# Three gate/up columns computed inside self-attention's tail, the second half's down product awaited column by column, and the last latents' store awaited later

## The diff under test

`EARLY = 3` columns of the first half move from the feed-forward block into the tail of self-attention's TensorE program, between its last two steps. They use banks 4 to 7, 0 and 2, so the feed-forward's pairs now start with banks 4 to 7. In the down product the single wait for all 16 pairs of the second half becomes a wait ahead of every second column of its first bank. The wait for the last latents' store leaves the end of cross-attention: `lat_stored` becomes a signal of the whole kernel, awaited in `cross_out` by SyncE ahead of loading later latents and by VectorE ahead of its first write to `xn`.

```diff
+    def column(self, pe, banks, h, s, part):
+        bank = (4, 5, 0, 1)[s] + 2 * part
+        for k in range(JL):
+            ins = pe.matmul(banks[bank], self.gu[:, s, part, k * P:(k + 1) * P],
+                            self.x3[:, 4 * h:4 * h + 4, k, :], start=k == 0, stop=k == JL - 1)
+        ins.then_inc((self.gate_done, self.up_done)[part].sem, 1)
...
@@ cross_attention, SyncE
-                sp.wait_ge(lat_stored.sem, lat_stored.at(TURNS))
@@ cross_out, SyncE
                         sp.wait_ge(out_done.sem, out_done.at(t + 1))
+                        sp.wait_ge(lat_stored.sem, lat_stored.at(NT))
                         sp.dma_start(lat[u], latent_d[t + 2]).then_inc(lat_in[u].sem, 16)
@@ cross_out, VectorE
+                        dve.wait_ge(lat_stored.sem, lat_stored.at(NT))
                         for m in range(3):
@@ self_attention, TensorE
                 step(NT, 0, (False, True, True))
+                pe.wait_ge(early_in.x3_in[0].sem, early_in.x3_in[0].at(1))
+                pe.wait_ge(o_out.sem, o_out.at(2 * NT))
+                for s in range(EARLY):
+                    pe.wait_ge(early_in.gu_in[s].sem, early_in.gu_in[s].at(1))
+                    if s == 2:
+                        pe.wait_ge(q_out.sem, q_out.at(4 * NT))
+                        pe.wait_ge(x2_ready.sem, x2_ready.at(NT))
+                    for part in range(2):
+                        early_in.column(pe, banks, 0, s, part)
                 step(NT + 1, 1, (False, False, True))
@@ feed_forward, TensorE
-                for h in range(2):
-                    pe.wait_ge(x3_in[h].sem, x3_in[h].at(1))
-                    with pe.Fori(0, BLK // RING) as g:
-                        for s in range(RING):
...
+                def group(h, g, made=0):
+                    for s in range(made, RING):
+                        if s % 2 == 0:
+                            pe.wait_ge(silu_done.sem, silu_done.at(PH * h + 2 * g + s // 2 - 1))
+                            pe.wait_ge(prod_ready.sem, prod_ready.at(PH * h + 2 * g + s // 2 - 1))
+                        pe.wait_ge(gu_in[s].sem, gu_in[s].at(BLK // RING * h + g + 1))
+                        for part in range(2):
+                            early_in.column(pe, banks, h, s, part)
+                group(0, 0, EARLY)
+                with pe.Fori(1, BLK // RING) as g:
+                    group(0, g)
+                pe.wait_ge(x3_in[1].sem, x3_in[1].at(1))
+                with pe.Fori(0, BLK // RING) as g:
+                    group(1, g)
...
-                    if t % 4 == 0:
-                        pe.wait_ge(mt_ready.sem, mt_ready.at(PH * (h + 1)))
+                    if t == 0:
+                        pe.wait_ge(mt_ready.sem, mt_ready.at(PH))
                     if h > 0:
                         pe.wait_ge(res_ready.sem, res_ready.at(2 * (t - 3)))
                     for hf in range(2):
                         for j in range(BLK):
+                            if t == 4 and hf == 0 and j % 2 == 0:
+                                pe.wait_ge(mt_ready.sem, mt_ready.at(PH + j // 2 + 1))
```

More of the change, by code:

```diff
@@ L46 @@
 RING = 4
+EARLY = 3
 TH = N // 2
@@ L138, in __init__ @@
         self.x3_in = [Signal(nc, es, f"p5_x3_in{k}", 16) for k in range(2)]
+        self.gate_done, self.up_done = Signal(nc, es, "p5_gate_done"), Signal(nc, es, "p5_up_done")
+    def column(self, pe, banks, h, s, part):
[4 more added lines that the diff above has]
+        ins.then_inc((self.gate_done, self.up_done)[part].sem, 1)
     def load_weights(self, sp, n):
@@ L337, in perceiver_layer @@
         wo_in = Signal(nc, es, "wo_in", 16)
+        lat_stored = Signal(nc, es, "lat_stored", 16, 1)
         tern_in = Signal(nc, es, "tern_in", 48)
@@ L346, in perceiver_layer @@
             if phases >= 2:
-                cross_attention(nc, es, a, sb, psum, banks, ident, queries_d, end_d, latent_d, gate_up_q, big,
+                cross_attention(nc, es, a, sb, psum, banks, ident, queries_d, end_d, latent_d, gate_up_q, lat_stored, big,
                                 wo_in, first)
@@ L354, in perceiver_layer @@
                 cross_out(nc, es, a, sb, banks, identb, wmean, power, latent_d, x1_d, ternary_d, xq_t, xs,
-                          big, shared, wo_in, tern_in)
+                          big, shared, wo_in, tern_in, lat_stored)
                 if phases >= 4:
@@ L737, in _, with cross_attention @@
                     .then_inc(consts.sem, 1)
-def cross_attention(nc, es, a, sb, psum, banks, ident, queries_d, end_d, latent_d, gate_up_q, wo,
+def cross_attention(nc, es, a, sb, psum, banks, ident, queries_d, end_d, latent_d, gate_up_q, lat_stored, wo,
                     wo_in, first):
@@ L799, in cross_attention @@
         lat_done, lat_out = sig("lat_done"), sig("lat_out", ahead=2)
-        lat_stored = sig("lat_stored", 16, 1)
         amax_ready = sig("amax_ready")
@@ L1216, in cross_out @@
 def cross_out(nc, es, a, sb, banks, identb, wmean, power, latent_d, x1_d, ternary_d, xq_t, xs,
-              wo, shared, wo_in, tern_in):
+              wo, shared, wo_in, tern_in, lat_stored):
     st = ExitStack()
@@ L1970, in feed_forward @@
         x2_in = [sig(f"x2_in{h}", 16) for h in range(2)]
-        gate_done, up_done = sig("gate_done"), sig("up_done")
+        gate_done, up_done = early_in.gate_done, early_in.up_done
         silu_done = sig("silu_done", ahead=2)
@@ L1991, in gates @@
         def gates(q):
-            return psum[:, 4 * (q % 2):4 * (q % 2) + 2, :]
+            return psum[:, 4 - 4 * (q % 2):6 - 4 * (q % 2), :]
         def ups(q):
-            return psum[:, 4 * (q % 2) + 2:4 * (q % 2) + 4, :]
+            return psum[:, 6 - 4 * (q % 2):8 - 4 * (q % 2), :]
         def upper_halves(q):
```

## The computation

```python
x = x + xattn(layernorm(x), ctx)           # 16 heads over 257 keys, then @ Wo.T
x = x + attn(layernorm(x), wq, wk, wv, wo) # ternary weights, int8 activations
x = x + ffn(layernorm(x), w_gate, w_up, w_down)

def ffn(x, w_gate, w_up, w_down):          # 1024 -> 4096 -> 1024
    gate = q_act(x) @ q_w(w_gate).T        # block floating point, blocks of 32
    up   = q_act(x) @ q_w(w_up).T
    inter = silu(gate) * up
    return q_act(inter) @ q_w(w_down).T
```

## The kernel as it stood

| What | Value |
|---|---|
| median of 3 runs | 1604.96 us |
| profiled execution, its own time | 1601.71 us |
| its span | 1599.9 us |
| PE busy | 1357.6 us (85%) |
| DVE busy | 1217.6 us (76%) |
| gate/up matmuls, L2202 | 1024 in 223.65 us, 1251.69 to 1475.34 |
| down matmuls, L2220 | 256 from 1476.9, 256 from 1538.16 (58.01 us) |
| granted clock 1232 to 1235.1 / 1235.1 to 1246 / 1246 to 1251.6 | 0.87 / 0.71 / 0.50 |
| granted clock 1251.6 to 1256.8 / 1256.8 to 1262 | 0.51 / 1.00 |
| last two Wo loads, 1 MB each, issue to landing | 10.1 us (median) |
| first `in_down` load of the feed-forward, 1 MB, issue to landing | 7.4 us |
| DMA rate while its queues are full | about 400 GB/s |

### Profiler output for the unedited kernel

How to read it: one execution, slowest core, us unless ns; L and a number is a source line. 1 busy time by engine, 2 the same in 40 slices (tenths; PEclk the granted TensorE clock), 3 DMA queues, 4 the chain that set the end, 5 groups by cost and what they waited for, 6 DMA issues and landing times. The chain is left out here.

```text
span 1599.9 us, 21025 instructions
## 1 busy us (share of the span) xinstructions
PE 1357.6 (85%) x6454; PEld 805.2 (50%) x6472; DVE 1217.6 (76%) x1909; ACT 641.5 (40%) x1210; POOL 124.8 (8%) x88
## 2 busy tenths in 40 slices
PE   6999948778878778776999994789884799999989
PEld 6665445565646655653444442456552344444434
DVE  4999869999999999993588888178886466854951
ACT  2333346666666566661122222355543243232000
POOL 1001000000000000000000000100000000332730
PEclk9999978999999899988999997899997799999999
DMA  6999753644536536447355365201113466553110
GB/s 252 381 386 411 281 184 97 212 164 158 199 119 219 209 99 230 158 158 261 138 204 190 143 203 205 79 34 60 39 59 132 166 234 227 180 181 122 78 66 40
DMA packets 122685, 278.30 MB, mean 174 GB/s; under 512 B 11088, under 2 KB 39664, under 8 KB 119952
## 3 DMA queue, kind: packets, MB, share of 16 engines
q1 hardware_dynamic: 98448, 203.26, 36.3%
q10 hardware_dynamic: 24192, 74.46, 12.1%
HBM read 212.43 MB, written 58.75 MB: 169 GB/s over the span
## 5 line engine op out<-in xcount | busy, mean ns | idle before, releaser
L2202 PE MATMUL psum<-big 128*128 128x512 bf16 x1024 | 223.6, 382 | 4.0 <-DVEq L66 4.0
L1160 PE MATMUL psum<-at_t,kr 128*128 128x512 f32 x256 | 134.4, 673 | 42.0 <-ACT at_t L1043 42.0
L2202 PEld LDWEIGHTS psum<-big 128*128 128x128 bf16 x1024 | 100.7, 98 | 126.7 <-issue 7.6
L1141 PE MATMUL psum<-kr_t,qs 128*128 128x257 f32 x512 | 117.6, 382 | 7.0 <-ACT qs L1003 4.9
L1448 PE MATMUL psum<-big,shared 128*128 128x512 f32 x256 | 112.2, 599 | 10.9 <-DVEq L66 10.9
L715 PE MATMUL psum<-big 128*128 128x512 f32 x256 | 112.5, 595 | 0.0
L1141 PEld LDWEIGHTS psum<-kr_t,qs 128*128 128x128 f32 x512 | 95.5, 190 | 30.2 <-issue 12.6
L170 POOL TENSOR_TENSOR sd<-ve,power 128x1 f32<-128x1 f32 x40 | 28.4, 709 | 1027.3 <-DVE ve L1399 735.3
L2113 DVE TENSOR_TENSOR prod<-prod,psum 128x1024 f32<-128x1024 f32 x32 | 39.1, 1221 | 88.3 <-PE psum L2202 88.3
L1160 PEld LDWEIGHTS psum<-at_t,kr 128*128 128x128 f32 x256 | 51.8, 213 | 105.4 <-issue 93.5
L1843 PE MATMUL psum<-big,xq_t 128*128 128x512 bf16 x367 | 91.6, 401 | 10.9 <-ACTq L66 6.1
(11 more groups left out here) (197 smaller groups left out, 2578.1 us busy)
## 6 DMA issues: line engine op xcount, KB each, us to landing
big<-gate_up_q SPq DMA_DIRECT2D x64, 512.0 KB, 3.7
w<-in_gate_up SPq DMA_DIRECT2D x18, 1024.0 KB, 5.6
rows<-in_bit_w ACTq DMA_DIRECT2D x32, 512.0 KB, 9.1
big<-in_gate_up SPq DMA_DIRECT2D x16, 1024.0 KB, 8.9
gate_up_q<-q SPq DMA_DIRECT2D x32, 512.0 KB, 3.4
raw<-in_bit_w ACTq DMA_DIRECT2D x32, 512.0 KB, 6.9
w<-in_down SPq DMA_DIRECT2D x12, 1024.0 KB, 11.5
kv<-in_ctx SPq DMA_DIRECT2D x36, 256.0 KB, 3.3
```

What stands on the lines that cost most here:

```text
L1141: ins = pe.matmul(banks[t][:, 0:L], qs[:, u, cc, t * P:(t + 1) * P], kr_t[:, u % 2, cc, :], start=cc == 0, stop=cc == CH - 1)
L1160: ins = pe.matmul(banks[6 + cc][:, :], kr[:, u, j, cc * P:(cc + 1) * P], at_t[:, j, :], start=j == 0, stop=j == NC - 1)
L2202: ins = pe.matmul(banks[4 * v + 2 * part + s % 2], gu[:, s, part, k * P:(k + 1) * P], x3[:, 4 * h:4 * h + 4, k, :], start=k == 0, stop=k = ...
```

## Expected

TensorE was taken to bound all three places, idling at a seam in each. Savings of 3.3 + 6.8 + 1.0 = 11.1 us take 1604.96 to about 1594 us, range 1588 to 1600.

## Measured

Run time went down by 0.52%.

| | before | after |
|---|---|---|
| median | 1608.32 us (6 runs, 1602.68 to 1610.3) | 1597.11 us (6 runs, 1593.85 to 1598.95) |
| ratio of the runs | 1 | 0.9948, 95% interval 0.9931 to 0.9966 |
| profiled execution, its own time | 1601.71 us | 1598.77 us |
| its span | 1599.9 us | 1597.0 us |

The account below looks back on a forecast made before the run.

Parts of the forecast that it names:

- the store's wait: Cross-attention to Wo product: without the barrier, TensorE waits only for the last Wo loads, landing near 741.8; saves about 3.3 us.
- the early columns: Self-attention's end: three feed-forward columns run while TensorE idles 11.61 us before the last transposes; saves about 6.8 us.
- the middle of the down product: Between the down product's halves: TensorE's release passes to VectorE's residual adds after its last clamp; gains 1.0 us.
- The columns fit into the idle time at full clock: Self-attention's tail: 48 matmuls take 10.3 us at full clock, nearly all within the idle time; the last transposes are undelayed.
- The fifth column's load queues behind 2 MB: Feed-forward start: first refilled ring slot lands near 1260.5, so the fifth column ends near 1264.5 instead of 1271.3.
- a slower kernel: Early columns at half clock delay later work 9 us, next block's loads slow Wo loads; ends near 1606, chance 0.03.
- The sum: Whole kernel: 3.3 + 6.8 + 1.0 = 11.1 us saved, so 1604.96 falls to about 1594 us.

## Afterwards

### Why the prediction was right in its total and wrong in two terms

I predicted 1594 us, 11.1 us under the first median of before, from three terms: 3.3 for the store's wait, 6.8 for the early columns, 1.0 in the middle of the down product. Measured were 1597.11 us against 1608.32 in six runs each, a ratio of 0.9948 (0.9931 to 0.9966), or 8.4 us (5.5 to 11.1). The prediction started from three runs of the kernel before with a median of 1604.96 us.

**The main cause** of the gain is that 48 gate/up matmuls, the three early columns, run in what was idle time of TensorE. Alone they took the kernel to 0.9978 of before (0.9961 to 0.9994, 3.5 us), and in the trace they shorten the stretch from self-attention's last transposes to the end of the gate/up matmuls by 3.75 us in the changed kernel (228.70 to 224.95) and by 4.8 us alone. The runs do not rank the parts, for with the late wait for the store alone the ratio was 0.998 (0.9965 to 0.9996); the traces do, which give that part 1.5 us. With the columns, and loads in the order of the change, three kernels took 223.9 to 225.0 us for that stretch; three without them took 227.7 to 228.7. What keeps the gain at less than half of the 10.5 us of work moved is that they bring TensorE to the fifth column before its weights are there, as their load is queued behind two of 1 MB each: a wait of 4.25 us, with half clock behind it. With that column's load issued ahead of those 2 MB, which nobody waited for on the critical path, the same stretch took 217.9 us and the whole kernel 0.99 of before (0.9875 to 0.9925).

*The columns fit into the idle time at full clock, and the last transposes start as before*: right. 48 matmuls took 10.52 us (10.3 predicted), at a granted clock of 1.00, and 1.26 us of idle time was left.

*The fifth column's load queues behind 2 MB, and the columns save 6.8 us*: the wait was foreseen, but its cost was under-sized. I put the landing at 1260.5 on the time axis of before. Measured from the last transposes, the fifth column starts at 1264.36 - 2.78 = 1261.58 on that axis. That is half a microsecond behind the start that my sum implies (a fifth column that ends at 1264.5 starts near 1261.1) and 1.1 behind the landing that I named. And I had taken only one stretch of half clock, at the first matmuls, where there were two: behind the 4.25 us of waiting the granted clock was 0.50 for 3 us and 0.60 for 3 more, in which 17 matmuls ran, and at the full rate of 0.213 us it would have been 28. That is 11 x 0.213 = 2.3 us. Together these make up 2.8 of the 3.05 us between 6.8 and 3.75. The Trainium skill, "DMA: Bandwidth & Descriptors", section "Queues, rings and completion order", says that on each DMA engine the descriptors of one issuing engine are consumed in ring order. The runs agree: the same 512 KB landed 9.7 us after issue behind the two 1 MB loads, and 4.8 us when issued first.

*Without the store's wait the Wo loads land near 741.8, and TensorE starts 3.3 us sooner*: wrong, and this is the step that failed. I took 10.1 us, the median of two loads, and counted it from the second one's issue. In the kernel before they took 8.2 and 12.0 us, and TensorE needs the second: it landed at about 731.5 + 12.0 = 743.5, only some 0.7 us ahead of the store itself (734.94 + 9.3 = 744.2), and 1.6 us ahead of the first Wo matmul at 745.13. From the Wo loads' issue to the first Wo matmul three kernels with the barrier's wait took 14.56 us in the mean and three without it 13.10: 1.5 us gained instead of 3.3. In the changed kernel's profile TensorE's idle time was 10.65 us against 10.86, because the Wo loads happened to be issued later against its last matmul (3.0 us ahead instead of 3.5) and the second took 12.8 us instead of 12.0. With the late wait alone the idle time was 8.67 us, and the kernel took 0.998 of before (0.9965 to 0.9996), an interval that holds 3.3 us as well as 1.5; that the term was too large is shown by the landing times and not by the total. I had named the next block's loads, issued earlier, as what could slow the Wo loads in a slower kernel. They did not: the second Wo load took 12.0, 12.7 and 12.9 us in three kernels that hold them back, and 12.8, 12.1 and 11.8 us in three that do not. What slows it is the store, which stands beside the Wo loads in all six: with the store and ScalarE's four loads issued behind the Wo loads, the second of these took 9.2 us and the idle time fell to 6.53 us. The Trainium skill, "DMA: Bandwidth & Descriptors", section "Issuing engines are not separate DMA queues", says that DMAs of different issuing engines run on the same 16 DMA engines and interleave. By that rule ScalarE's store slows SyncE's loads, and the landing times (11.8 to 12.9 us with the store beside them, 9.2 without) agree.

*In the middle the gain is 1.0 us, since bank 0 is freed only after VectorE's last clamp*: right, within 0.1 us. The time from the end of the gate/up matmuls to the second half's first matmul fell from 62.82 to 61.93 us, and the releaser became the residual add. With this part alone it was 61.95 us, and the total could not be told from before (1.0003, 0.9989 to 1.0017). The second half itself was another 1.1 us shorter in the changed kernel (58.03 to 56.95), as half clock lasted 3 us behind the idle time instead of 5, which I had not predicted. Neither the waits alone (57.96) nor the columns alone (57.71) brought it, but all three kernels that have both did (56.95 to 57.06); why is open.

*The sum*: in the two profiles 0.2 + 3.75 + 0.9 + 1.1 = 5.95 us come from the places that the change touches. The spans show 2.9 only, since the profiled execution of before was 2.9 us ahead at the end of cross-attention, in unchanged code. With 1.5 us for the store's wait in place of the 0.2 of one profile the sum is 7.25 us, which lies in the interval of the ratio (5.5 to 11.1 us). The three parts run alone multiply to 0.998 x 0.9978 x 1.0003 = 0.9961, within the interval of the whole. That the median came within about 3 us of 1594 is in part luck. The terms were 1.8 and 3.05 us too large, some 4.9 us in all; a microsecond that nobody predicted took back part of it, and the range of 12 us covered the rest.

### What to carry to other kernels

When work is moved ahead of a block's start, its consumers reach the next load earlier by as much: order the loads at that start by when they are needed, and put what is needed late behind the ring's first slot. Before a wait is taken off a barrier, look for the transfer that lands last behind it, by its own landing time and not by a median of its line: here one that landed 0.7 us ahead of the awaited store capped the gain near 1.5 us. To bring such a transfer forward, look at what is moved beside it; here it was the store that cost it 3 us. Compare two profiles by distances between events of the unchanged work, since spans carry the scatter of stages that nobody touched.

### What the runs showed of the hardware that I had not expected

An idle time of 3.6 us (ahead of the feed-forward) and those of 4.25 and 4.95 us were each followed by half clock: the granted clock was 0.55 from 1253.6 to 1260.1, and 0.50 in the first 3 us behind each of the longer ones. After 1.58 us of idle time, ahead of the down product, it stayed at 1.00.

The same 256 matmuls of the down product's second half, behind an idle time of about 5 us, took 57.96 us with the spread waits of the down product alone (idle 4.97 us) and 56.95 in the changed kernel (idle 4.95 us). The granted clock was 0.50 for 5 us in the first and for 3 us in the second. So the half clock behind like pauses can differ by some 2 us, worth a microsecond here, which is as much as the effect one wants to read. It came out alike, 56.95 to 57.06 us, in all three kernels with the early columns and the spread waits together.

Two 1 MB loads issued back to back on one queue landed 8.2 and 12.0 us after their issue beside a 1 MB store, and 7.6 and 9.2 us without it. Six kernels with the store beside the loads show 11.8 to 12.9 us for the second, whether or not another 2 MB of loads were issued on ScalarE's queue behind the store; these cost it nothing that shows.
